# Rotary keys in a fused transformer kernel: half heads exchanged by transfers instead of a second projection

**Trace summary.** The page is one execution under the profiler, slowest core; times in us unless marked ns, Lnnn a source line. Parts: engine busy times, 40 slices in busy tenths (PEclk is TensorE's granted clock), DMA queues, the critical chain, the costliest instruction groups (busy, mean ns, idle before and its releaser), DMA issues. The chain is left out here.

```text
span 5567.4 us, 84574 instructions
## 1 busy us (share of the span) xinstructions
PE 4159.7 (75%) x24604; PEld 2860.6 (51%) x24605; DVE 3005.4 (54%) x8503; ACT 2084.0 (37%) x4708; POOL 1228.4 (22%) x1617
## 2 busy tenths in 40 slices
PE   5776488819928999997555827778969999986606
PEld 3554255506715777775435714555646666653305
DVE  5665677613444555555652257773225565655586
ACT  3776143402204555553111203343124444442371
POOL 3442121140040000001775513231100000000061
PEclk8999688859969999998777958898989999997858
DMA  5442422131225000000105944441000000000001
GB/s 122 92 86 57 110 48 48 33 137 60 64 74 178 7 4 6 4 4 30 51 5 155 253 118 84 82 82 34 0 27 7 4 6 4 6 38 10 0 0 60
DMA packets 216339, 304.60 MB, mean 55 GB/s; under 512 B 37911, under 2 KB 173423, under 8 KB 207922
## 3 DMA queue, kind: packets, MB, share of 16 engines
q1 hardware_dynamic: 178098, 256.49, 17.7%
q0 software_dynamic: 27648, 36.18, 2.7%
q10 hardware_dynamic: 10368, 9.44, 0.5%
HBM read 190.74 MB, written 138.94 MB: 59 GB/s over the span
## 5 line engine op out<-in xcount | busy, mean ns | idle before, releaser
L481 DVE TENSOR_REDUCE L1nmax<-L1score 128x2 f32<-128x512 f32 x256 | 174.8, 683 | 233.7 <-PE L1score L376 233.7
L1746 POOL DMA_INDIRECT x_slots<-L1fh,L1fslot_of x256 | 256.0, 1000 | 79.3 <-issue 79.0
L1047 DVE TENSOR_REDUCE L3nmax<-L3score 128x1 f32<-128x512 f32 x256 | 173.9, 680 | 164.2 <-PE L3score L373 164.2
L314 ACT COPY L3pT<-L3ptp 128x512 f32<-128x512 f32 x256 | 150.2, 587 | 281.8 <-PE L3ptp L389 281.7
L1632 PE MATMUL L3fb<-L3fdownT,x 128*128 128x256 f32 x384 | 87.4, 388 | 217.9 <-DVE x L1600 217.6
L1055 ACT ACTIVATE L1prob<-L1score,L1nmax 128x256 f32<-128x256 f32 x512 | 239.7, 479 | 13.7 <-issue 7.5
L2392 DVE CUSTOM_DVE_ANT_0 L0masked<-L0score,L0maskrows 128x256 f32<-128x256 f32 x512 | 192.0, 419 | 77.8 <-issue 74.9
L2397 DVE TENSOR_REDUCE L2nmax<-L2score 128x2 f32<-128x512 f32 x256 | 171.8, 685 | 95.9 <-PE L2score L2585 94.9
L489 PE MATMUL L1work<-L1stream,L1wkv 128*128 128x256 f32 x512 | 125.2, 388 | 125.4 <-DMA L1stream<-in_ctxT 123.1
L2507 ACT ACTIVATE L0fprobT<-L0ftscore 128x512 f32<-128x512 f32 x256 | 147.5, 602 | 170.9 <-PE L0ftscore L2602 169.3
L2397 DVE TENSOR_REDUCE L0fnmax<-L0fscore 128x2 f32<-128x512 f32 x256 | 172.7, 684 | 59.4 <-PE L0fscore L2585 58.0
(11 more groups left out here) (517 smaller groups left out, 11327.1 us busy)
## 6 DMA issues: line engine op xcount, KB each, us to landing
L1fwgu<-in_L1fwgu SPq DMA_DIRECT2D x64, 384.0 KB, 3.8
L0ks<-k_parts SPq DMA_DIRECT2D x96, 128.0 KB
L1fwd<-in_L1fwd SPq DMA_DIRECT2D x64, 192.0 KB, 4.1
L2ks<-k_parts SPq DMA_DIRECT2D x96, 128.0 KB
x_slots<-L1empty SPq DMA_DIRECT2D x8, 1344.0 KB, 14.9
L1fxs<-x_slots SPq DMA_DIRECT2D x64, 168.0 KB, 4.2
m_slots<-L0fnothing SPq DMA_DIRECT2D x9, 1024.0 KB, 11.2
moe0rows<-m_slots SPq DMA_DIRECT2D x72, 128.0 KB, 2.0
```

Source lines behind the costliest of these rows:

```text
L314: nc.scalar.copy(pT[p][:, :, :].rearrange("p a b -> p (a b)"), ptp[:, :]).then_inc(S["pT_copied"], 1)
L481: return nc.vector.tensor_reduce(nmax[:, p, :], bank[:, :].rearrange("p (t k) -> p t k", t=QT), AX.X, ALU.max, negate=True)
L1047: return nc.vector.tensor_reduce(nmax[:, p, 0:1], bank[:, :], AX.X, ALU.max, negate=True)
L1746: nc.gpsimd.indirect_dma_start(dram["x_slots"], bass.IndirectOffsetOnAxis(slot_of[par][:, t, k:k + 1], 0), h[par][:, t, :], None, bounds_c ...
```

**Timings so far.**

| what | us |
|---|---|
| median of 3 runs (5567.3 to 5570.24) | 5569.3 |
| profiled execution, its own time | 5569.27 |
| its span | 5567.4 |
| TensorE matmuls busy, whole span | 4159.7 (75%) |
| VectorE busy, whole span | 3005.4 (54%) |
| ScalarE busy, whole span | 2084.0 (37%) |
| layer 3 attention: first weight load issued at | 4077.55 |
| first VectorE work on its first batch, released by that batch's load | 4088.83 |
| first scores at | 4135.29 |
| last output projection starts at | 4988.9 |

**Computes.**

```python
def rope_rotate_k(k):
    n = k.shape[1]
    half = ROT_DIM // 2
    inv_freq = 1.0 / ROPE_BASE ** (jnp.arange(0, ROT_DIM, 2, dtype=jnp.float32) / ROT_DIM)
    theta = jnp.arange(n, dtype=jnp.float32)[:, None] * inv_freq[None, :]
    angles = jnp.concatenate([theta, theta], axis=-1)
    cos = jnp.cos(angles)[None, :, None, :].astype(k.dtype)
    sin = jnp.sin(angles)[None, :, None, :].astype(k.dtype)
    k_rope, k_pass = (k[..., :ROT_DIM], k[..., ROT_DIM:])
    neg_half = jnp.concatenate([-k_rope[..., half:], k_rope[..., :half]], axis=-1)
    k_rope = k_rope * cos + neg_half * sin
    return jnp.concatenate([k_rope, k_pass], axis=-1)
```

**Patch.** The second projection and its weights are dropped. ScalarE copies the plain projected keys into `plain`; the sync engine's queue exchanges the half heads by four transfers of 32 partitions each from `plain` to `turned`; VectorE then does both multiplications and the sum in slots 6 and 8, a step apart from the prologue jobs. TensorE's scores wait for a new semaphore, `k_ready`. The jobs' slots are laid out anew.

```diff
 # sync engine, per batch, ahead of the load of batch c + 2
+                            if rotation:
+                                for half in range(2):
+                                    rotation["move"](sp, half, 2 * i + par)
...
 # vector engine, slot h of batch c
                         jobs(h)
                         jobs(h + 0.5)
+                        if rotation and not last and h in rotation["slots"]:
+                            rotation["rotate"](dve, rotation["slots"][h], c + 1, 1 - par)
...
 # tensor engine, ahead of the scores
+                    if rotation and h % 8 == 0:
+                        pe.wait_ge(S["k_ready"], 2 * c + h // 8 + 1)
...
-        plan = [("c", 0, 2), ("k", 0, 4), ("kr", 0, 5), ("k", 2, 6), ("kr", 2, 7), ("v", 0, 8), ("h", 0, 8.5),
+        plan = [("c", 0, 2), ("k", 0, 4), ("k", 2, 5), ("v", 0, 7), ("h", 0, 8.5),
                 ("v", 4, 9), ("q", 0, 10), ("kl", 0, 11), ("q", 2, 12), ("kl", 2, 13), ("vl", 0, 14), ("vl", 4, 15)]
...
-            wkr = sb("wkr", [P, KT, INNER])
...
-            if kind == "kr":
-                return project(nc, work, wkr, cT, (m, m + 1))
...
-            to, table = (mixed, cos) if kind == "k" else (turned, sin)
-            ins = nc.vector.tensor_tensor(to[:, :, :], work[:, :].rearrange("p (a b) -> p a b", a=2),
-                                          table[:, :].unsqueeze(1).to_broadcast([P, 2, SEQ]), ALU.mult)
-            if kind == "k":
-                return ins
-            ins.then_inc(S["rope"], 1)
-            eng.wait_ge(S["rope"], (MT // 2) * c + m // 2 + 1)
-            return nc.vector.tensor_tensor(kT[par][:, m:m + 2, 0:SEQ], mixed[:, :, :], turned[:, :, :], ALU.add)
+            wait(eng, S["k_ready"], 2 * (c - 1) + m // 2 + 1)
+            return nc.scalar.copy(flat(plain[m // 2][:, :, :]), work[:, :])
+
+        def move_halves(sp, i, c):
+
+            sp.wait_ge(S["pro_copied"], NP * c + kinds_at["k", 2 * i] + 1)
+            for at in range(0, P, 32):
+                sp.dma_start(turned[i][at ^ 32:(at ^ 32) + 32, :, :], plain[i][at:at + 32, :, :]
+                             ).then_inc(S["stacked"][i], 16)
+
+        def rotate(dve, i, c, par):
+
+            dve.wait_ge(S["pro_copied"], NP * c + kinds_at["k", 2 * i] + 1)
+            dve.wait_ge(S["stacked"][i], 64 * (c + 1))
+            nc.vector.tensor_tensor(turned[i][:, :, :], turned[i][:, :, :],
+                                    sin[:, :].unsqueeze(1).to_broadcast([P, 2, SEQ]), ALU.mult)
+            nc.vector.tensor_tensor(plain[i][:, :, :], plain[i][:, :, :],
+                                    cos[:, :].unsqueeze(1).to_broadcast([P, 2, SEQ]), ALU.mult).then_inc(S["rope"], 1)
+            wait(dve, S["scores"], 16 * (c - 1))
+            dve.wait_ge(S["rope"], 2 * c + i + 1)
+            nc.vector.tensor_tensor(kT[par][:, 2 * i:2 * i + 2, 0:SEQ], plain[i][:, :, :], turned[i][:, :, :], ALU.add
+                                    ).then_inc(S["k_ready"], 1)
```

More of the change, by code:

```diff
@@ L94, in attention_stage @@
         qT_of, kT_of, v_of = fns["q"], fns["k"], fns["v"]
+        rotation = fns.get("rotation")
         order = sorted([(s, "epi", j) for j, s in enumerate(fns["epi_slots"])]
@@ L146, in _ @@
                                 sp.dma_start(dst, src).then_inc(S["stream"][par], 16)
+                    if rotation:
+                        for c in range(BATCH - 2, BATCH):
+                            for half in range(2):
+                                rotation["move"](sp, half, c)
                 wait(sp, S["zeroed"], 16 * len(fns["fills"]))
@@ L246, in prologue @@
                         pro_copy(j, c, half, par)
+                    if rotation:
+                        for i in range(2):
+                            rotation["rotate"](dve, i, c, par)
                 def head():
@@ L942, in make @@
         if latents:
-            wkr = sb("wkr", [P, KT, INNER])
             gammax, betax = sb("gammax", [P, KT]), sb("betax", [P, KT])
             cos, sin = sb("cos", [P, SEQ]), sb("sin", [P, SEQ])
-            turned, mixed = sb("turned", [P, 2, SEQ]), sb("mixed", [P, 2, SEQ])
+            plain = [sb(f"plain{i}", [P, 2, SEQ]) for i in range(2)]
+            turned = [sb(f"turned{i}", [P, 2, SEQ]) for i in range(2)]
             ch, cT = sb("ch", [P, QT, D]), sb("cT", [P, KT, SEQ])
-            weights += [(wkr[:, :, :], dram[L + "wkr"].rearrange("(k p) m -> p k m", p=P)),
-                        (gammax[:, :], dram[L + "gammax"]), (betax[:, :], dram[L + "betax"]),
+            weights += [(gammax[:, :], dram[L + "gammax"]), (betax[:, :], dram[L + "betax"]),
                         (cos[:, :], dram["cos64"]), (sin[:, :], dram["sin64"])]
@@ L1059, in pro_engine @@
         def pro_engine(j):
-            return "dve" if kinds[j][0] in ("h", "c", "kr") or (latents and kinds[j][0] == "k") else "act"
+            return "dve" if kinds[j][0] in ("h", "c") else "act"
         def score_needs(u):
@@ L1066, in score_needs @@
             return kinds_at["q", u // 4 * 2] + 1 if u % 4 == 0 else None
-        frees = {"q": "scores", "k": "scores", "kr": "scores", "kl": "scores", "v": "pv", "vl": "pv"}
+        frees = {"q": "scores", "k": None if latents else "scores", "kl": "scores", "v": "pv", "vl": "pv"}
         return dict(weights=weights, norm=norm, bias=bias, gate=2, empty=empty, fills=fills,
@@ L1071, in make @@
                     norm_wait=norm_wait, score_needs=score_needs,
+                    rotation=dict(slots={6: 0, 8: 1}, move=move_halves, rotate=rotate) if latents else None,
                     q=q_of, k=k_of, v=lambda par, hh, k: v[par][:, k, hh, :],
@@ L3206, in lay_out @@
     a["ctx"] = f["ctx_1024"].reshape(BATCH, QT, P, D).transpose(0, 2, 1, 3)
-    turn64 = (np.arange(512) // 64) * 64 + (np.arange(512) + 32) % 64
-    a["L3wkr"] = f["L3_xattn_Wkv"][:, turn64]
     a["L3gamma"], a["L3beta"] = col(f["L3_xattn_gamma_l"]), col(f["L3_xattn_beta_l"])
```

**Forecast.** TensorE, busy 96.46 of 100 us, was taken to bound the layer 3 stage. 55 us from projections, about 7 from the first batch and 1 to 2 from the weight load gave about 63; 2 allowed for the burst; forecast 5508 us, 5493 to 5530.

**After the run.** Faster: a run takes 1.3% less time than it did.

The changed kernel took 5498.63 us (median of 4 runs, 5490.20 to 5507.06) beside 5569.77 us of the kernel before (4 runs, 5567.30 to 5578.44). The ratio is 0.9866, with a 95% interval of 0.9853 to 0.9879: 71 us less. The profiled execution took 5492.52 us with a span of 5490.7 us, 76.7 us less than the span before.

The account below looks back on a forecast made before the run.

Parts of the forecast that it names:

- Two projections per batch: Layer 3 loop, TensorE: two projections removed in each of 15 batches, 1.82 us each, 55 us saved.
- The first batch's projections: Batch 0, ahead of the loop: one copy, one projection and one copy remain of 10.5 us, about 7 us saved.
- the weight load: Ahead of the first batch: the 512 KB weight load that disappears may give 1 to 2 us.
- the remaining key projection: Batch 0, ahead of the loop: the one projection left there, taken at about 2 us.
- The burst of three VectorE operations: VectorE, per half: three operations gathered into about 2 us before the next row maximum and division; 2 us allowed in all.
- The argument of the forecast: Layer 3 loop: TensorE has a whole slot of other work in hand during VectorE's burst.
- The transfers: Between key copy and rotation: eight 64 KB transfers per batch have some 7 us; four issues should add about 2 us.
- The way to be slower that the forecast named: Transfers land after over 12 us, VectorE blocks, TensorE idles about 3 us more per half than saved: 5,660 us; slower: 0.03.

**Why the prediction was right.**

The forecast was 5508 us with a range of 5493 to 5530; the kernel took 5498.63 us, 71 us less than before. The main cause is the one forecast: in layer 3's attention TensorE was busy 96.46 of 100 us at the full granted clock, and the change took two projections per batch from it. With those matmuls alone put back into the changed kernel (each key projection done twice into the same bank) the kernel took 5552.56 us, 54.9 us more, and the stretch from the first scores to the store behind the stage grew from 792.0 to 843.8 us. That is 52 of the 70.7 us by which the change had shortened this stretch.

- **Two projections per batch, forecast at 2 x 15 x 1.82 = 55 us: right, slightly oversized.** An added projection costs 1.73 us (3.62 us for the doubled one, 1.89 us for one), so 52 us. The 1.82 us were read from the start of a job to the start of the next work and hold about 0.09 us for the change of job. The change removes that too: with 2 x 15 x 0.09 = 2.7 us it would account for most of the 4.3 us that the runs leave over. That was not tested, and the rest of the 4.3 us is not explained.
- **Left out of the sum: what the freed slots were used for.** The sum counted the projections and took the new order of jobs as neutral. In the trace of before, the turn of h (the transposes of the normalised latents) stood behind a v projection in the same slot and waited 0.81 us for ScalarE to empty the shared PSUM bank; the change puts the v projection a slot earlier, where scores and transposes cover that copy. With the turn put back right behind the v projection, the stretch grew by 14.6 us, one microsecond per batch, and the kernel took 5509.11 us. The row with this wait was in the trace and was not read as something that the change would end. The same kind of wait, 0.75 us in each batch ahead of the second output projection, is still in the changed kernel. With the two projections' matmuls and the turn's wait both put back the kernel took 5560.85 us against 5570.35 us, ratio 0.9983 (0.9972 to 0.9995): only the part ahead of the first scores and the small rest are left. These 14.6 us are a fifth of the gain in the stretch and stood in no term of the forecast; without it the kernel took the 5509.11 us above, beside a forecast of 5508. That the terms of the forecast met this so closely is partly chance: the first batch's part was taken too large, and 2 us were allowed for a burst that cost nothing.
- **The first batch's projections, which run alone ahead of the loop, forecast at 7 us and another 1 to 2 us for the weight load: oversized, and it does not repeat.** From the first weight load's issue to the first scores the gain was 7.0 us in one trace of the changed kernel and 2.5 us in the other (57.74 us before, 50.72 and 55.22 us after). The load gave 1.6 us, as forecast (1.2 to 1.8 us over all traces of the runs). The order of jobs came out as forecast as well, but the sum took the remaining key projection at 2 us, and it took 3.78 us. In the trace before, the granted clock was 0.50 (1.2 GHz) during the first projection and 1.00 during the second; after the change it was 0.50 through both, though the second starts 4.5 us behind the first in either trace. TensorE had been idle for most of the 20 us before them. The Trainium skill (TensorE: Matmul & The Clock Gate, "What's actually happening") says that the slow clock is the default state and activity releases it; the traces agree in so far as all start this work at 0.50 and run it at 1.00 later. In one trace of the changed kernel the clock was at 1.00 from the v projection on; in the other it was 0.53 there, rose to 1.00 in the transposes behind it, fell to 0.62 and 0.51 in the next two projections, and only then stayed at 1.00. Why the same kernel differs so is open.
- **The burst of three VectorE operations that rotates half of the keys, allowed 2 us in all: it cost nothing that shows, thanks to its place.** In the middle of the stage (4300 to 4850 us) of the changed kernel no transposes of the probabilities wait longer than 0.2 us for VectorE. With the v projection moved one slot later, so that two slots in a row had no job for TensorE, the transposes waited 1.63 us in every batch for the division behind the burst; together with the wait of the turn this cost 40.1 us in the stretch and 43.6 us in time (5541.25 us). The argument of the forecast, that TensorE has a whole slot of other work in hand, holds in this order of jobs, and not in a near one.
- **The transfers, forecast to land in time: right.** Without them, and without the waits for them, the kernel took 5496.67 us beside 5497.63 us, with batches of 49.82 us where they are 49.84 us with them. VectorE has no idle time ahead of the rotation, which comes 7.5 to 8 us behind the copy that the transfers read, near the 7 us of the forecast. When they landed is not recorded. The way to be slower that the forecast named, transfers landing after 12 us or more with VectorE stuck behind them, did not occur. The Trainium skill (SBUF — State Buffer, "A bandwidth-pool intuition that's wrong (but worth ruling out)") says that contention for the on-chip memory is structural, such as a locked port, and not a shared limit of bandwidth; this comparison is in line with that, within 0.1 us per batch, at a DMA busy share of only 0.06.

Added up, the stretch and the part ahead of it became 77.7 us shorter in one trace of the changed kernel (70.7 and 7.0) and 73.9 us in the other (71.4 and 2.5). The median difference of 71 us has an interval of 67 to 82 us (0.0121 and 0.0147 of 5569.77 us), which holds both. The times of one kernel also vary by tens of microseconds from stages ahead of this one, where no part of the change acts.

**What to carry to other kernels.**

Where one engine was busy nearly all the time at its full clock, work taken from it came off one for one (52 us for two projections of 1.73 us in 15 batches), and the exchange done by transfers cost nothing with 7.5 to 8 us between its source and its use. When jobs leave a slotted schedule, read the waits between their neighbours too: two jobs on one PSUM bank in the same slot cost 1 us per batch here, and putting them in two slots, with scores and transposes between them, removed it. Freed slots are not free everywhere: two empty ones in a row behind a burst on another engine exposed 1.6 us per batch that the order with single empty slots hides.

**What the hardware showed that was not expected.**

The second projection ahead of the loop ran at 1.2 GHz in all five traces in which the changed order has single projections there, 3.78 us in place of the 1.99 us of the one trace before. How long the slow clock then lasted was not the same from trace to trace: the way from the first weight load's issue to the first scores took 50.7 us in one trace of the changed kernel and 55.2 us in another. A gain of a few microseconds there can't be read from one trace.

Four transfers of 64 KB between partitions of the on-chip memory took the issuing queue 2.42 us in one trace, 0.6 us each; the forecast allowed about 2 us for them, from a transfer of another kind. From 4300 to 4850 us DMA's busy share was 0.06 with them and 0.02 without, and the largest groups of rows on the other engines were no slower for it: with and without the transfers the scores' matmuls took 641 ns, the exponentials 693 ns, and the row maxima 682 and 681 ns.
